# Attention products per clip of 32 keys and 64 channels, written to four PSUM banks in one run per block

### What does this kernel compute?

```python
h = dct(frames(x))                              # 256 x 32 x 512
# attention on layernorm(h), per clip and head:
q_s, k_s, v_s = x @ wq + bq, x @ wk + bk, x @ wv + bv        # 8 heads of 64
q_p, k_p      = x @ wqp + bqp, x @ wkp + bkp                 # 8 heads of 12
logits = q_s @ k_s.T * d ** -0.5 - pdist2(q_p, k_p) * pscale
attn   = softmax(logits)                        # 32 x 32 per clip and head
h = h + (attn @ v_s) @ wo + bo
h = h + ffn(layernorm(h))                       # one of 8 experts per row, chosen by channel 0
```

### Which lines change?

The scores and the transposed tiles now lie in one PSUM tensor of four banks. The probabilities, their sums and their transposes get four tiles instead of two. One transposition of 128 x 256 elements per tile puts each clip's 32 keys on that clip's 32 partitions; the zeroed block-diagonal form is gone. The attended channels are made by 32 matmuls per tile (clip, pair of heads, head of the pair), with 32 keys, 64 channels and 32 queries each, where clip c writes to bank c; before they were 8 per tile with 128 keys, 64 channels and 128 queries. The four tiles of a block follow each other in one run, with one semaphore at its end. ScalarE and VectorE read a tile's attended channels across the four banks, each waiting for the other to be done with the tile before. The order on VectorE and ScalarE is changed accordingly.

```diff
-        tr = [ctx.enter_context(nc.psum_tensor(f"transposed{k}", [P, 512], f32)) for k in range(2)]
+        four = ctx.enter_context(nc.psum_tensor("transposed_scores", [P, 4, 512], f32))
+        tr = [four[:, k, :] for k in range(2)]
         ro = [ctx.enter_context(nc.psum_tensor(f"row_out{k}", [P, 512], f32)) for k in range(2)]
         qk = [ctx.enter_context(nc.psum_tensor(f"qk_out{k}", [P, 512], f32)) for k in range(2)]
-        sc = [ctx.enter_context(nc.psum_tensor(f"scores{k}", [P, 2, HEADS, FRAMES], f32))
-              for k in range(2)]
+        sc = [four[:, 2 + k, :].rearrange("p (t h k) -> p t h k", t=2, h=HEADS) for k in range(2)]
...
         rs = sb("z_scale", [P, T], f32, part1)
-        mx = sb("score_max", [P, 2, HEADS], f32, part1)
-        sm = sb("prob_sum", [P, 2, HEADS], f32, part1)
-        rc = sb("prob_scale", [P, 2, HEADS], f32, part1)
+        mx = sb("score_max", [P, T, HEADS], f32, part1)
+        sm = sb("prob_sum", [P, T, HEADS], f32, part1)
+        rc = sb("prob_scale", [P, T, HEADS], f32, part1)
         stat1 = sb("stat1", [P, T, 6], f32, part1)
...
         kf = sb("k_features", [P, HEADS, BLOCK], f32, part1)
-        prob = sb("prob", [P, 2, HEADS, FRAMES], f32, part1)
-        prob_t = sb("prob_t", [P, 2, HEADS, P], f32, part1)
+        prob = sb("prob", [P, T, HEADS, FRAMES], f32, part1)
+        prob_t = sb("prob_t", [P, T, HEADS, FRAMES], f32, part1)
         ot_h = sb("attended_t_high", [P, 2, CC, P], f32r, part1)
...
+        def attended(t):
+
+            return four[:, :, t * P:(t + 1) * P].rearrange("p k (c q) -> p k c q", c=CC)
+
+        def by_clip(o, t):
+
+            return o[:, t % 2, :, :].rearrange("p c (k q) -> p k c q", k=CLIPS)
+
         def z_affine(cc):
...
             pool.wait_ge(bias_done, 1)
-            pool.memset(prob_t[:, :, :, :], 0.0).then_inc(prob_t_zero, 1)
...
                     pool.wait_ge(inverted, i * T + t + 1)
-                    pr = prob[:, t % 2, :, :]
-                    pool.tensor_tensor(pr, pr, rc[:, t % 2, :].unsqueeze(2).to_broadcast([P, HEADS, FRAMES]),
+                    pr = prob[:, t, :, :]
+                    pool.tensor_tensor(pr, pr, rc[:, t, :].unsqueeze(2).to_broadcast([P, HEADS, FRAMES]),
                                        ALU.mult).then_inc(normed, 1)
...
                 act.wait_ge(shifted, i * T + t + 1)
-                act.activation(prob[:, t % 2, :, :], prob[:, t % 2, :, :], ACT.Exp).then_inc(exped, 1)
+                act.activation(prob[:, t, :, :], prob[:, t, :, :], ACT.Exp).then_inc(exped, 1)
...
                     act.activation(v[:, t, :], ro[t % 2][:, :], ACT.Copy).then_inc(v_ev, 1)
-                    if t < T - 1:
-                        exponent(i, t)
+                    for e in ((0, 1), (2, 3), (), ())[t]:
+                        exponent(i, e)
                 for t in range(T):
-                    act.wait_ge(pv_mm, i * T + t + 1)
+                    act.wait_ge(pv_mm, i + 1)
                     if t >= 2 or not first:
                         act.wait_ge(wo_mm, i * T + t - 1)
-                    act.activation(ot_h[:, t % 2, :, :], tr[t % 2][:, :], ACT.Copy).then_inc(ot_high, 1)
-                    if t == 0:
-                        exponent(i, T - 1)
+                    if t or not first:
+                        act.wait_ge(ot_low, i * T + t)
+                    act.activation(by_clip(ot_h, t), attended(t), ACT.Copy).then_inc(ot_high, 1)
                     for cc in ((), (0, 1), (2,), (3,))[t]:
...
                 s = sc[t // 2][:, t % 2, :, :]
-                k = t % 2
-                if t >= 2:
-                    dve.wait_ge(probs_t, i * T + t - 1)
-                dve.tensor_reduce(mx[:, k, :], s, XA, ALU.max).then_inc(max_d, 1)
+                if not (isinstance(i, int) and i == 0):
+                    dve.wait_ge(probs_t, (i - 1) * T + t + 1)
+                dve.tensor_reduce(mx[:, t, :], s, XA, ALU.max).then_inc(max_d, 1)
                 dve.wait_ge(max_d, i * T + t + 1)
-                dve.tensor_tensor(prob[:, k, :, :], s, mx[:, k, :].unsqueeze(2).to_broadcast([P, HEADS, FRAMES]),
+                dve.tensor_tensor(prob[:, t, :, :], s, mx[:, t, :].unsqueeze(2).to_broadcast([P, HEADS, FRAMES]),
                                   ALU.subtract).then_inc(shifted, 1)
             def total(i, t):
-                k = t % 2
                 dve.wait_ge(exped, i * T + t + 1)
-                dve.tensor_reduce(sm[:, k, :], prob[:, k, :, :], XA, ALU.add).then_inc(summed, 1)
+                dve.tensor_reduce(sm[:, t, :], prob[:, t, :, :], XA, ALU.add).then_inc(summed, 1)
                 dve.wait_ge(summed, i * T + t + 1)
-                if t >= 2:
-                    dve.wait_ge(normed, i * T + t - 1)
-                dve.reciprocal(rc[:, k, :], sm[:, k, :]).then_inc(inverted, 1)
+                dve.reciprocal(rc[:, t, :], sm[:, t, :]).then_inc(inverted, 1)
             def spread(i, t, first):
                 dve.wait_ge(normed, i * T + t + 1)
-                if t >= 2 or not first:
-                    dve.wait_ge(pv_mm, i * T + t - 1)
-                elif t == 0:
-                    dve.wait_ge(prob_t_zero, 1)
-                for c in range(CLIPS):
-                    q = slice(32 * c, 32 * c + 32)
-                    last = dve.transpose(prob_t[q, t % 2, :, 32 * c:32 * c + 32], prob[q, t % 2, :, :])
-                last.then_inc(probs_t, 1)
+                if t == 0 and not first:
+                    dve.wait_ge(pv_mm, i)
+                dve.transpose(prob_t[:, t, :, :], prob[:, t, :, :]).then_inc(probs_t, 1)
             def attended_low(i, t):
                 dve.wait_ge(ot_high, i * T + t + 1)
-                dve.tensor_tensor(ot_l[:, t % 2, :, :], tr[t % 2][:, :].rearrange("p (c r) -> p c r", c=CC),
-                                  ot_h[:, t % 2, :, :], ALU.subtract).then_inc(ot_low, 1)
+                dve.tensor_tensor(by_clip(ot_l, t), attended(t), by_clip(ot_h, t), ALU.subtract).then_inc(ot_low, 1)
...
                 shift(i, 1)
-                for t in range(2):
+                shift(i, 2)
+                total(i, 0)
+                shift(i, 3)
+                for t in range(1, T):
                     total(i, t)
+                for t in range(T):
                     spread(i, t, first)
-                    shift(i, t + 2)
-                total(i, 2)
                 attended_low(i, 0)
-                total(i, 3)
                 attended_low(i, 1)
-                spread(i, 2, first)
-                spread(i, 3, first)
                 if nxt:
...
                     else:
-                        pe.wait_ge(shifted, T * i)
+                        pe.wait_ge(ot_low, T * i)
                 for hd in (2 * m, 2 * m + 1):
...
-            def attend(i, t):
-                pe.wait_ge(probs_t, i * T + t + 1)
-                pe.wait_ge(v_ev, i * T + t + 1)
-                if t >= 2:
-                    pe.wait_ge(ot_low, i * T + t - 1)
-                for hd in range(HEADS):
-                    half = 64 * (hd % 2)
-                    last = pe.matmul(tr[t % 2][half:half + HD, (hd // 2) * P:(hd // 2 + 1) * P],
-                                     v[:, t, hd * HD:(hd + 1) * HD], prob_t[:, t % 2, hd, :],
-                                     start=True, stop=True)
+            def attend(i):
+
+                pe.wait_ge(shifted, T * (i + 1))
+                for t in range(T):
+                    pe.wait_ge(probs_t, i * T + t + 1)
+                    pe.wait_ge(v_ev, i * T + t + 1)
+                    pe.nop(nofuse=True)
+                    for m in range(PAIRS):
+                        for c in range(CLIPS):
+                            keys = slice(FRAMES * c, FRAMES * (c + 1))
+                            for j in range(2):
+                                hd = 2 * m + j
+                                last = pe.matmul(attended(t)[HD * j:HD * (j + 1), c, m, :],
+                                                 v[keys, t, hd * HD:(hd + 1) * HD], prob_t[keys, t, hd, :],
+                                                 start=True, stop=True)
                 last.then_inc(pv_mm, 1)
...
                 values(i, 3)
-                attend(i, 0)
-                attend(i, 1)
+                attend(i)
                 if nxt:
                     transpose_z(i + 1, 0)
                     transpose_z(i + 1, 1)
                 project(i, 0)
-                attend(i, 2)
                 project(i, 1)
                 if nxt:
                     transpose_z(i + 1, 2)
-                attend(i, 3)
                 project(i, 2)
```

More of the change, by code:

```diff
@@ L259, in audio_tower @@
             sem("bias_step"), sem("ps_mm"), sem("vb_ready"), sem("ob_mm"), sem("bias_done"))
-        table_cleared, prob_t_zero, xs_zero = sem("table_cleared"), sem("prob_t_zero"), sem("xs_zero")
+        table_cleared, xs_zero = sem("table_cleared"), sem("xs_zero")
```

### Where does the old version spend its time?

One profiled execution on the slowest core, in us unless ns is written; L12 is line 12 of the kernel. 1 busy time (PEld: TensorE's weight loads), 2 busy tenths in 40 slices (PEclk: granted clock), 3 DMA queues, 4 the chain that ended last, 5 costly groups with the idle time before them and its releaser, 6 DMA issues. The chain is left out here.

```text
span 1434.7 us, 29879 instructions
## 1 busy us (share of the span) xinstructions
PE 1338.6 (93%) x11086; PEld 1078.5 (75%) x11087; DVE 754.2 (53%) x1600; ACT 547.4 (38%) x855; POOL 515.8 (36%) x653
## 2 busy tenths in 40 slices
PE   3789999999999999999999999999999818999997
PEld 2577778787878887787878787878787617888876
DVE  3527273645555463737372737364553646555554
ACT  2434444444444444443444444444443331111111
POOL 3324141515151514142332415151513034656654
PEclk9799999999999999999999999999999968999999
DMA  9131312213040404040303132231205144444443
GB/s 223 20 44 45 38 48 35 58 23 70 10 80 0 80 9 70 15 65 29 51 29 51 42 38 54 26 66 14 51 0 111 61 147 127 146 157 156 157 146 102
DMA packets 51821, 96.59 MB, mean 67 GB/s; under 512 B 13822, under 2 KB 14206, under 8 KB 51786
## 3 DMA queue, kind: packets, MB, share of 16 engines
q1 hardware_dynamic: 34146, 59.88, 21.2%
q0 software_dynamic: 13712, 35.82, 8.1%
q10 hardware_dynamic: 3928, 0.40, 0.3%
HBM read 49.14 MB, written 35.78 MB: 59 GB/s over the span
## 5 line engine op out<-in xcount | busy, mean ns | idle before, releaser
L1087 PE MATMUL qk_out<-z_t_high,wqk_high 128*128 128x512 f32 (+1 forms) x640 | 265.2, 414 | 6.7 <-DVE z_t_low L774 6.3
L1087 PE MATMUL qk_out<-z_t_high,wqk_low 128*128 128x512 f32 (+1 forms) x640 | 254.6, 398 | 0.0
L1087 PE MATMUL qk_out<-z_t_low,wqk_high 128*128 128x512 f32 (+1 forms) x640 | 253.9, 397 | 0.0
L1087 PE MATMUL row_out<-w_ffn_halves,z_t_high 128*128 x568 | 184.2, 406 | 4.7 <-DVE result L1044 2.6
L651 ACT ACTIVATE q_features<-qk_out,bias_scalar 64x512 f32<-64x512 f32 x128 | 87.5, 683 | 165.7 <-PE qk_out L1087 160.5
L1087 PEld LDWEIGHTS qk_out<-z_t_high,wqk_high 128*128 128x128 f32 (+1 forms) x640 | 118.2, 185 | 39.8 <-DVE z_t_low L774 8.6
L756 DVE BATCH_NORM_STATS2 stat<-h 128x6 f32<-128x512 f32 x64 | 44.4, 694 | 192.1 <-ACT h L591 192.1
L1087 PEld LDWEIGHTS qk_out<-z_t_high,wqk_low 128*128 128x128 f32 (+1 forms) x640 | 118.0, 184 | 32.4
L1087 PEld LDWEIGHTS qk_out<-z_t_low,wqk_high 128*128 128x128 f32 (+1 forms) x640 | 118.9, 186 | 26.1 <-issue 0.2
L498 POOL TENSOR_TENSOR prob<-prob,prob_scale 128x256 f32<-128x256 f32 x64 | 39.5, 617 | 242.7 <-DVE prob_scale L847 242.7
L858 DVE STREAM_TRANSPOSE prob_t<-prob 32x256 f32<-32x256 f32 x256 | 111.5, 436 | 27.7 <-POOL prob L498 24.5
(11 more groups left out here) (142 smaller groups left out, 2691.8 us busy)
## 6 DMA issues: line engine op xcount, KB each, us to landing
h_rows<-h SPq DMA_DIRECT2D x64, 257.0 KB, 2.9
samples<-in_x SPq DMA_DIRECT2D x64, 128.0 KB
w_ffn_halves<-in_L_ffn_W SPq DMA_DIRECT2D x8, 1024.0 KB, 7.5
samples<-in_x SPq DMA_DIRECT2D x64, 120.0 KB
q_features<-v SPq DMA_DIRECT2D x65, 96.0 KB
k_features<-v SPq DMA_DIRECT2D x65, 96.0 KB
gathered<-h_rows,index_now POOLq DMA_INDIRECT x71, 3.4
out<-result,index_now POOLq DMA_INDIRECT x71, 2.9
```

What stands on the lines that cost most here:

```text
L1087: last = pe.matmul(out_ap, w, m, start=n == 1, stop=n == 3 * len(pairs))
```

### What were the times without the change?

| | |
|---|---|
| time, median of 3 runs | 1441.08 us (1436.92 to 1442.2) |
| profiled execution: time, span | 1436.47 us, 1434.7 us |
| TensorE matmul busy | 1338.6 us, 93% |
| TensorE weight load busy | 1078.5 us, 75% |
| VectorE busy | 754.2 us, 53% |
| ScalarE busy | 547.4 us, 38% |
| GpSimd busy | 515.8 us, 36% |
| granted TensorE clock, mean | 0.974 of full speed |

### What happened to the run time?

Slower: a run takes 3.4% more time than it did.

| | before | after |
|---|---|---|
| time, median | 1439.0 us (1433.9 to 1442.2, 4 runs) | 1485.7 us (1484.6 to 1488.9, 4 runs) |
| ratio | | 1.0337, 95% interval 1.0319 to 1.0355 |
| profiled execution: time, span | 1436.5 us, 1434.7 us | 1484.6 us, 1482.4 us |
| TensorE matmul busy | 1338.6 us, 93% | 1339.2 us, 90% |
| VectorE busy | 754.2 us | 668.3 us |

The kernel became 3.4% slower. The last row is worked out from the timelines: from the start of the attention products of the fourth block to those of the fourteenth it was 319.62 to 998.52 us before and 324.64 to 1036.04 us after, over ten. The loop covers thirteen blocks, so 3.25 us a block make 42 of the 47 us. The rest lies outside the loop, where the run of attention products stops too: for 1.62 us in the second block and for 3.66 us in the last.

The account below looks back on a forecast made before the run. TensorE was taken to bound the kernel: 1.4 us saved on the attention run, less waits of 0.7 and 0.2 us, net 0.5 us a block, 8 us in sixteen, about 1433 us. Predicted 1432 us, range 1408 to 1464.

Parts of the forecast that it names:

- entry and exit: Run of narrow matmuls on TensorE: about 0.1 us extra on entering and 0.1 us on leaving.
- The pace of the new products: Attention products on TensorE: 256 records at the scores' 10.8 ns each, 2.76 us a block.
- Four tiles in three runs: Attention products before the change: 3.80 us plus 0.6 us for entries and exits, 4.4 us per block.
- The rival named: Attention run: 64-column loads onto 32 rows overlap less, 20 ns a record, 5.3 us, kernel near 1470 us; slower 0.28.
- The wait for the first attended tile: First projection waits for whole run, ScalarE and VectorE, about 1.5 us; z transpositions cover 0.85 us; 0.7 us new wait.
- The wait at the end of a block: Later in the block, where VectorE is full: 0.2 us of new wait.
- The gain in transpositions: VectorE's transpositions fall to a quarter, but are off the path, so no time was counted for them.

### Why was the prediction wrong?

The forecast was 1432 us with a range of 1408 to 1464, faster by 0.5 us a block. The changed kernel took 1485.7 us where the kernel before took 1439.0.

**The main cause is the supply of instructions to TensorE, for which the prediction had no term.** It priced the 256 short matmul records of a block as one run of 2.76 us, 3.0 us with entry and exit. In the changed kernel this run took 4.9 us in the mean of the thirteen blocks of the loop, and up to 5.6 us.

The change adds 192 matmul records and 192 weight loads to TensorE's loop body. The body no longer stays loaded: each block fetches 9 packets of 16 KB, where it fetched none. The change also puts 256 short records in one run, which uses up 512 instructions within 3 us. In each of the thirteen blocks the run stopped, for 1.6 us in the mean and 2.0 us at most, with every engine idle, and in nine of them TensorE's clock then fell to half (1.2 GHz) for a few microseconds.

Both halves are needed. With the same 384 instructions added to the old kernel in short runs, the kernel took 1469.9 us, 31 us over before, of which 21 us are the work added. With them in one run of 256 it took 1507.5 us. With the run of the changed kernel cut in three and all its matmuls kept, it took 1435.5 us. With the loop body brought back to its old size by leaving out three quarters of the score matmuls, and the run left whole, a block took 66.3 us, and no run stopped once the body was loaded. With the 1.7 us of left-out work put back that is 68.0 us, an estimate; set against the changed kernel's 71.1 us, the supply costs 3.1 us a block, 40 us in thirteen.

Three parts of these 3.1 us can be read from the trace. The stop is 1.6 us. The start of a block is 0.6 us: its first product starts 0.65 us after its operand is ready, and 0.06 us in the kernel that fetches nothing. The clock is the third: four blocks without the fall took 70.4 us in the mean, eight with it 71.3 us, so the fall costs about 0.9 us where it comes, roughly, since the stops differ in length too; over thirteen blocks of which nine had it that is 0.6 us a block. The three make 2.8 of the 3.1 us.

The Trainium skill, "Runtime: NRT & Kernel Launch", section "Instruction fetch mechanics", gives TensorE 128 KiB, 2048 instructions, refilled in blocks of 16 KiB, 256 instructions each. The packets seen here are 16 KB. By its figure the 9 packets of a block are about 2300 instructions, an estimate, and the old body with 384 fewer about 1900: one above 2048, one below, which agrees with the packets. The page also calls the cost of crossing a 16 KiB boundary mostly hidden. Inside a block that agrees with the spread-out additions, where no run stopped once the loop was running. It does not agree with one long run, which lost 1.6 us to its stop; there the measurement decides.

**The pace of the new products was nearly right.** The prediction took 10.8 ns a record from the scores. Without the stop the run took 2.94 us, 11.5 ns a record. Four tiles in three runs had been counted as 4.4 us, so the gain on this term, without a stop, is 1.3 us a block where 1.4 us were forecast. The Trainium skill, "TensorEngine Tiling (Array Packing)", section "Key Properties", says that tiles of the array load weights and multiply independently of each other. The 11.5 ns are in keeping with that, for one such 32 x 64 weight load alone is recorded at 131 ns; no run here shows what part of the overlap is due to it.

**The rival named was the wrong one.** The way to a slower kernel was given as 20 ns a record because weight loads overlap less. In the block with the longest stop a mean of 22 ns did come out (5.64 us for 256 records), but 2.03 us of it were the stop, and 0.7 us over the undisturbed 2.94 us came with half clock. A mean over a run hides that; the timeline shows it.

**The wait for the first attended tile was right in size**: 0.7 us forecast, 0.52 us without the stop, since the projection can only start when the whole run, ScalarE and VectorE are done.

**The wait at the end of a block was too small.** It had been put at 0.2 us. In the changed kernel the next block's first product came 1.3 us late in the mean (16.8 us in thirteen blocks), and still 0.8 us with the smaller loop body, where nothing is fetched. The 0.8 us are a wait for the low part of z. The 0.5 us that the changed kernel has beyond them are time in which that part is ready: the profile names it for the whole wait, but the product starts 0.65 us after it is done. The attention products of tiles 2 and 3 used to stand between the projections and hid VectorE's chain there: the first row tile, its statistics, its store to memory, the third row tile, which waited 1.71 us for that store, and then the low part of z. With the two tiles put back between the projections TensorE stood 0.3 us at this place (3.9 us over twelve blocks), and 0.4 us of the 3.9 were put down to the low part of z.

**The gain in transpositions was worth nothing, as forecast.** VectorE fell from 754.2 to 668.3 us busy, one transposition of 128 x 256 taking 0.40 us where there had been four of 0.44 us. TensorE, not VectorE, carries the loop.

Even without the supply of instructions the change would have gained nothing in the loop: 68.0 us a block, by the estimate above, against 67.9 us before. The 1.3 us of the run went into the two waits, 0.5 us and 0.8 us. With the run cut the kernel is faster by 3.6 us in 1439, ratio 0.9969 (0.9953 to 0.9985), but a block of the loop took 67.9 us as before: the attention products fell from 3.95 to 3.05 us, and the waits for the first attended tile (0.6 us) and at the start of the block (0.3 us) took that back. I did not try a changed kernel with a full computation and a loop body small enough to stay loaded.

### What carries over to other kernels?

Splitting a matmul into smaller ones multiplies instructions, so count those of the loop body and look at the instruction queue of the profile: packets in every pass of a loop mean that it is being fetched again. Here that cost about 0.7 us a pass while long matmuls gave it time, and a stop of 1.4 to 2.9 us more wherever 256 short records followed each other, so keep such runs short and put long products between them. Work that seems to interrupt a sequence of products may be what hides another engine's chain; see what waits behind it before it is gathered into one place.

### What did the runs show of the hardware?

An idle "issue" in the middle of one line's matmuls came in every block of the loop in two kernels of different shapes, both of which fetched their loop body anew: 1.4 to 2.0 us in the changed kernel and 2.0 to 2.9 us in the old one with one long run of scores. It did not come in the same run where nothing was fetched. The trace itself names no cause for it, and does not say which engine a packet of instructions is for; that they are TensorE's follows from the runs, which changed TensorE's matmuls alone.

The first product of a block started 0.58 to 0.74 us after its last operand was made, in the mean, in all four kernels that fetched, and 0.06 to 0.07 us after it in the two that did not. The profile shows this as a wait for VectorE in some blocks and as "issue" in others. These are the twelve starts behind a jump back to the top of the loop. In the changed kernel the starts in front of the loop's first pass and behind its last one came 0.06 us after the operand.

Stops of this length were followed by half clock in nine of the thirteen blocks and not in the others: the block whose stop was 2.03 us had it, from 328 us on, and the one with 1.74 us at 399 us did not. The last windows, 397.0 to 402.8 us, are those of the latter, with the granted clock at 1.00 through and behind the stop:

```profile
397.00:399.20 2.20, 2.20 (x154) 1.74 (x154) 0.00 (x0) 0.60 (x1) 0.00 (x0) 1.00 0.03 7
399.20:400.90 1.70, 0.01 (x1) 0.00 (x0) 0.00 (x0) 0.00 (x0) 0.00 (x0) 1.00 0.00 0
400.90:402.80 1.90, 1.85 (x109) 1.81 (x109) 0.00 (x0) 0.28 (x1) 0.00 (x0) 1.00 0.03 9
```
